# Layer statistics for the second attention and the local transformer, taken per group of four batches behind each group's update of X

## The edit

Statistics of the second attention are taken at the end of `expert_ffn`, group by group, behind the group's update of X, and those of the local transformer at the end of each `back(q)` of the second attention. The semaphores for this belong to the whole program, so that the next block can wait on them. In the second attention, groups 0 and 1 are normalized at the start, groups 2 and 3 between `front(q + 1)` and `back(q)`.

```diff
+def ln_part_dve(dve, c, ln, X, q):
+    stats_done, ln_step, _ = ln
+    at = range(QUAD * q, QUAD * q + QUAD)
+    for b in at:
+        dve.bn_stats(c.stats[:, b, :], X[:, b, :]).then_inc(stats_done, 1)
+    dve.wait_ge(stats_done, 2 * QUAD * q + QUAD)
+    for b in at:
+        dve.bn_aggr(c.meanvar[:, b, :], c.stats[:, b, :]).then_inc(stats_done, 1)
+    dve.wait_ge(stats_done, 2 * QUAD * q + 2 * QUAD)
+    at = slice(QUAD * q, QUAD * q + QUAD)
+    dve.tensor_scalar(c.vareps[:, at], c.meanvar[:, at, 1], LN_EPS, None, ALU.add).then_inc(ln_step, 1)
+
+def ln_part_pool(pool, c, ln, q):
+    _, ln_step, rstd_done = ln
+    at = slice(QUAD * q, QUAD * q + QUAD)
+    pool.wait_ge(ln_step, q + 1)
+    pool.tensor_tensor(c.rstd[:, at], c.vareps[:, at], c.minus_half[:, at], ALU.pow).then_inc(rstd_done, 1)
...
 # expert_ffn, GpSimd, behind the issue of all gathers
+            for q in range(QUADS):
+                ln_part_pool(pool, c, c.ln2, q)
 # expert_ffn, VectorE, in the loop over the groups, behind the update of X
-            dve.wait_ge(x_step, 2 * B)
+                dve.wait_ge(x_step, QUAD * TOPK * (q + 1))
+                ln_part_dve(dve, c, c.ln2, X, q)
...
 # second_attention, GpSimd
-            ln_rstd_pool(pool, c, ln_step, rstd_done)
+            for q in range(QUADS):
+                ln_part_pool(pool, c, c.ln3, q)
 # second_attention, VectorE
-            ln_stats_dve(dve, c, stats_done, ln_step, X)
-            dve.wait_ge(rstd_done, 2)
-            for b in range(B):
-                dve.tensor_scalar(xn[:, b, :], X[:, b, :], c.meanvar[:, b, 0:1], c.rstd[:, b:b + 1],
-                                  ALU.subtract, ALU.mult).then_inc(xn_done, 1)
+            def normalize(q):
+                dve.wait_ge(c.ln2[2], q + 1)
+                for b in range(QUAD * q, QUAD * q + QUAD):
+                    dve.tensor_scalar(xn[:, b, :], X[:, b, :], c.meanvar[:, b, 0:1], c.rstd[:, b:b + 1],
+                                      ALU.subtract, ALU.mult).then_inc(xn_done, 1)
+
+            normalize(0)
             dve.wait_ge(ld, 80)
+            normalize(1)
...
                 dve.tensor_tensor(xq, proj[:, :, :], xq, ALU.add).then_inc(x_done, 1)
+                dve.wait_ge(x_done, q + 1)
+                ln_part_dve(dve, c, c.ln3, X, q)
 
             front(0)
             for q in range(QUADS):
                 if q + 1 < QUADS:
                     front(q + 1)
+                if q + 2 < QUADS:
+                    normalize(q + 2)
                 back(q)
...
 # local_transformer, GpSimd
-            ln_rstd_pool(pool, c, ln_step, rstd_done)
 # local_transformer, VectorE
-            ln_stats_dve(dve, c, stats_done, ln_step, X)
-            dve.wait_ge(rstd_done, 2)
+            dve.wait_ge(c.ln3[2], QUADS)
```

More of the change, by code:

```diff
@@ L101, in __init__ @@
         self.minus_half = sb("minus_half", [P, B])
+        sem = lambda name: ctx.enter_context(nc.semaphore(name))
+        self.ln2 = [sem("ln2_" + n) for n in ("stats_done", "ln_step", "rstd_done")]
+        self.ln3 = [sem("ln3_" + n) for n in ("stats_done", "ln_step", "rstd_done")]
     def sem(self, name):
@@ L706, in second_attention @@
         ld = sem("ld")
-        stats_done, ln_step, rstd_done, xn_done = sem("stats_done"), sem("ln_step"), sem("rstd_done"), sem("xn_done")
+        xn_done = sem("xn_done")
         tx_done, tc_done, xnT_ready, ctxT_ready = sem("tx_done"), sem("tc_done"), sem("xnT_ready"), sem("ctxT_ready")
@@ L938, in local_transformer @@
         ld_c, ld_attn, ld_ffn = sem("ld_c"), [sem("ld_attn0"), sem("ld_attn1")], [sem("ld_ffn0"), sem("ld_ffn1")]
-        stats_done, ln_step, rstd_done = sem("stats_done"), sem("ln_step"), sem("rstd_done")
         zeroed, tab_done, ln_out = sem("zeroed"), sem("tab_done"), sem("ln_out")
```

## What the kernel has to compute

```python
def _layernorm(x, axis=-1, eps=1e-05):
    m = jnp.mean(x, axis=axis, keepdims=True)
    v = jnp.var(x, axis=axis, keepdims=True)
    return (x - m) / jnp.sqrt(v + eps)

x = x + L0_xattn(_layernorm(x), ctx)      # 16 heads
x = x + L0_ffn(_layernorm(x))             # 8 experts, top 2, sorted rows
x = x + L1_xattn(_layernorm(x), ctx)      # (xn + softmax(q k^T) v) Wo^T + bo, per batch
x = x + L1_ffn(_layernorm(x))             # 6 layers of local attention and a gated ffn
```

## Where the time went without the edit

| what | value |
|---|---|
| time, median of 3 | 2133.21 us |
| profiled execution | 2132.29 us, span 2130.5 us, granted TensorE clock 0.946 |
| busy share of the span | PE 87%, DVE 77%, POOL 70%, ACT 65% |
| second attention, first to last work | 360.70 to 436.07 us |
| local transformer, first work | 436.57 us |

### One profiled run, no edit

The page is one execution under the profiler, slowest core; times in us unless marked ns, Lnnn a source line. Parts: engine busy times, 40 slices in busy tenths (PEclk is TensorE's granted clock), DMA queues, the critical chain, the costliest instruction groups (busy, mean ns, idle before and its releaser), DMA issues.

```text
span 2130.5 us, 71958 instructions
## 1 busy us (share of the span) xinstructions
PE 1855.3 (87%) x30452; PEld 1315.9 (62%) x30452; DVE 1650.8 (77%) x2699; ACT 1381.2 (65%) x2428; POOL 1494.7 (70%) x715
## 2 busy tenths in 40 slices
PE   6992480748999999999999999999999999999996
PEld 4662250525666766666766666676676766666675
DVE  6883013458888888888888988888888888888884
ACT  3660120226777777777777777777777777777774
POOL 0002305038888888888888888888888888888893
PEclk9995695759999999999999999999999999999999
DMA  1001232012221112211122111221111211111111
GB/s 41 8 4 34 68 100 64 0 60 64 55 53 36 40 43 63 55 37 39 34 71 53 39 37 35 75 52 37 34 41 49 74 39 35 40 35 41 41 41 26
DMA packets 122702, 95.70 MB, mean 45 GB/s; under 512 B 43809, under 2 KB 112802, under 8 KB 122402
## 3 DMA queue, kind: packets, MB, share of 16 engines
q1 hardware_dynamic: 120354, 87.11, 16.1%
q0 software_dynamic: 2048, 4.20, 0.7%
HBM read 29.39 MB, written 5.24 MB: 16 GB/s over the span
## 4 chain that ended last, share of the span: by engine, by line
PE 58%; ACT 13%; DVE 3%; issue 3%; POOL 2%; DMA 0%; SPq 0%; DVEq 0%; POOLq 0%; ACTq 0%
PE d_psQK L1484 16%; PE d_psM L1581 8%; PE d_psV L1547 6%; PE d_psV L1496 5%; PE d_psT L1526 4%; PE d_psS L1567 4%; PE d_psT L1505 3%; PE d_psT L1516 3%; PE d_psM L1619 3%; ACT L1386 3%; ACT d_gate L1386 3%; ACT d_qT L1365 2%; ACT d_sq L1355 2%; PE d_psM L1606 2%; PE d_psT L1547 2%
## 5 line engine op out<-in xcount | busy, mean ns | idle before, releaser
L1093 POOL TENSOR_TENSOR d_rn<-d_ss,d_mhalf 128x16 f32<-128x16 f32 x192 | 559.4, 2914 | 59.7 <-DVE d_ss L1202 58.3
L1085 POOL TENSOR_TENSOR d_ts<-d_raw,d_tab 128x1024 f32<-128x1024 f32 x192 | 503.6, 2623 | 65.3 <-ACT d_raw L1335 65.2
L1113 POOL TENSOR_TENSOR d_sd<-d_sd,d_rden 128x512 f32<-128x512 f32 x192 | 322.4, 1679 | 105.8 <-DVE d_rden L1179 105.8
L1484 PE MATMUL d_psQK<-d_w_qkv,d_xsT 128*128 128x512 f32 x768 | 378.2, 615 | 4.1 <-ACT d_xsT L1322 2.4
L1194 DVE TENSOR_TENSOR d_tc<-d_psQK,d_tab 128x1024 f32<-128x1024 f32 x192 | 234.9, 1223 | 109.3 <-ACT d_raw L1335 109.1
L1335 ACT ACTIVATE d_raw<-d_psQK 128x1024 f32<-128x1024 f32 x192 | 196.8, 1025 | 105.0 <-PE d_psQK L1484 103.9
L1202 DVE TENSOR_REDUCE d_ss<-d_sq 128x16 f32<-128x1024 f32 x192 | 233.1, 1214 | 13.3 <-ACT d_sq L1355 13.2
L1186 DVE SCALAR_TENSOR_TENSOR d_qr<-d_rn,d_rs 128x1024 f32<-128x1024 f32 x192 | 234.7, 1223 | 6.4 <-POOL d_rn L1093 6.4
L1209 DVE TENSOR_TENSOR d_rs<-d_tc,d_ts 128x1024 f32<-128x1024 f32 x192 | 233.8, 1218 | 0.6 <-POOL d_ts L1085 0.3
L1355 ACT ACTIVATE d_sq<-d_raw 128x1024 f32<-128x1024 f32 x192 | 202.7, 1056 | 4.7 <-ACT d_raw L1335 0.4
L1496 PE MATMUL d_psV<-d_w_qkv,d_xsT 128*128 128x512 f32 x384 | 202.9, 610 | 0.0
(11 more groups left out here) (193 smaller groups left out, 4353.8 us busy)
## 6 DMA issues: line engine op xcount, KB each, us to landing
d_vm<-d_v SPq DMA_DIRECT2D x384, 64.0 KB, 2.2
d_vs<-d_v SPq DMA_DIRECT2D x384, 64.0 KB, 2.1
d_w_qkv<-in_L_ffn_Wqkv SPq DMA_DIRECT2D x36, 256.0 KB
b_w<-in_L_ffn_W SPq DMA_DIRECT2D x16, 256.0 KB, 3.2
d_w<-in_l_w SPq DMA_DIRECT2D x18, 192.0 KB
d_w_o<-in_l_wo SPq DMA_DIRECT2D x12, 256.0 KB
d_xs<-d_Y SPq DMA_DIRECT2D x48, 64.0 KB, 2.1
d_xs<-d_Y SPq DMA_DIRECT2D x48, 56.0 KB, 2.1
```

Source lines behind the costliest of these rows:

```text
L1085: pool.tensor_tensor(ts[:, i % 2, :, :].rearrange("p (a h) d -> p a h d", a=2), raw[:, i % 2, :, :].rearrange("p (a h) d -> p a h d", a=2) ...
L1093: pool.tensor_tensor(rn[:, i % 2, :], ss[:, i % 2, :], mhalf[:, :], ALU.pow).then_inc(rn_done, 1)
L1113: pool.tensor_tensor(e, e, rden[:, i % 2, :].unsqueeze(2).to_broadcast([P, UH, KEYS]), ALU.mult)\
L1484: mm = pe.matmul(psQK[:, qk, :], xsT[:, n % 2, :], w_qkv[:, l % 2, at:at + UH * DH], start=True, stop=True)
```

## A guess before measuring

The prediction saw the change act at two seams between blocks, each bounded by what is ready last. Its terms, 2.2 + 1.6 + 2.6 - 7.2, gave -0.8 us, or 2132.4; it predicted 2132 us, 2126 to 2138.

## On the chip

Run time stayed within half a per cent, up by 0.3%.

The changed kernel took 2139.72 us (median of 18 runs, 2131.40 to 2145.22), the kernel before 2131.62 us (18 runs, 2126.91 to 2141.75). The ratio is 1.003, with a 95% interval of 1.0018 to 1.0042: slower by 3.8 to 9.0 us. (The two medians alone give 1.0038, inside that interval.) The forecast was 2132 us, 2126 to 2138.

What follows compares the result with a forecast made beforehand.

Steps and rivals of the forecast that it cites:

- The expert block was to end 2.5 us later: End of the expert block: last group's statistics 1.2 us, GpSimd's power for four columns 1.0 us, with handovers 2.5 us.
- The second attention's loads were to shift with the block: Start of the second attention: loads issued at the block's start shift with it, first matmul about 2.2 us later.
- Statistics and normalizing inside the second attention were to cost 1.6 us: Inside the second attention: statistics ahead of context copies 0.5 to 0.8 us each, 1.3 together; normalizing between adds 0.3.
- The end of the second attention was to be held back by 2.6 us: End of the second attention: statistics and power behind group 3 hold the block's end back by 2.6 us.
- The first projection of the local transformer was to win 7.2 us: Start of the local transformer: projection waits only for weights, transfers ended at about 445.6, instead of 453.08; 7.2 us gained.
- The sum, -0.8 us: Whole kernel: 2.2 + 1.6 + 2.6 - 7.2, or -0.8 us, giving 2132.4 us, no change.
- The pipeline behind was to pass on to the end what is won: Behind the local transformer's first projection: the pipeline passes the 7.2 us gained there on to the end.
- The strongest way to slower: Both block ends and context copies: power nearly 2.9 us, each copy waits 1.4; some 5 us more, 2137.5; slower 0.1.

## Afterwards

### Why the prediction was wrong

The main cause of the measured slowdown is the drain with which GpSimd ends the block that holds the gathers. A drain is an instruction of the engine's queue at the end of a block, and no engine begins the next block before all have ended this one. Here it ends 5.3 us behind GpSimd's last instruction. In the kernel before that was the issue of the last gather, at 355.15 us, so the drain ran beside the last update of X and was over at 360.46, 1.4 us behind that update. The change put a power on GpSimd behind the last group's statistics, at 359.67 to 360.68, and the drain ended at 365.99. The second attention began 6.5 us later, counted from the last gather's issue. With the four powers alone moved into the next block, everything else of the change kept, the ratio to the kernel before was 0.9985 (0.9972 to 0.9998) in place of 1.003; with nothing of the change but one 0.11 us memset on GpSimd behind the last update of X, it was 1.0027 (1.0011 to 1.0042).

Step by step:

- The expert block was to end 2.5 us later. This step failed, and cost the forecast most: 3.2 us of the 4.8 by which its sum missed at the first projection of the local transformer. The forecast took VectorE's last update as what ended the block and added 1.2 us of statistics and 1.0 us of power. Both sizes were fair: the statistics took 1.5 us from the first to the last, the power 1.01. But the end belonged to GpSimd, whose idle 5.55 us were in the trace of the kernel before, ended by its own queue. Measured: 6.5 us.
- The second attention's loads were to shift with the block. This held: the first transpose waited for the load of the output bias. The loads were there 1.1 us earlier within the block than TensorE's start had been, where the forecast gave them 0.3, so of 6.5 us 5.4 were left (14.58 to 20.01 us behind the last gather's issue); the forecast was 2.2.
- Statistics and normalizing inside the second attention were to cost 1.6 us. This had the waits right and the size roughly. From the first transpose to the last update both profiles of the changed kernel took 66.6 us, those of the kernel before 66.3 and 64.3: 1.3 us against their mean. But the 66.3 came at a granted clock of 0.71 and the 64.3 at 0.74, and the changed kernel had 0.73; against the profile with the nearer clock it is 2.3 us.
- The end of the second attention was to be held back by 2.6 us. This held: 2.92 us from the last update to the next block's first load, against 0.50.
- The first projection of the local transformer was to win 7.2 us. That was too much; 5.2 were won in the mean of two profiles each. That the weights would end the wait was right. Their landing was misread: the row of transfers covers 20 us from 436 in 40 slices and is filled up to the 24th, which ends at 448, not at 445.6 (from which, moreover, the projection at 453.08 is 7.5 us away, not 7.2). In the four profiles of the two kernels the last transfer ended 10.5 to 11.1 us into the block, and the changed kernel's projections came at 10.97 and 11.27.
- The sum, -0.8 us, should have been 5.43 + 1.29 + 2.42 - 5.15, or 4.0 us, at the first projection (means of two profiles each), and 5.3 us against the profile of the kernel before with the nearer clock. Both lie inside the interval of the timed ratio, 3.8 to 9.0 us. What the local transformer adds behind it differs between executions of one program: from the first projection to the end it took 1677.4 and 1679.9 us in the kernel before, 1681.6 and 1678.4 in the changed one. Whether any of the rest of the 6.4 us (0.3% of 2132) belongs to the change is open.
- The pipeline behind was to pass on to the end what is won. This fits within the intervals, which is a loose test. Counted from the last gather's issue to the first projection, against the mean of two profiles of the kernel before (96.66 us, from 97.92 and 95.39), the changed kernel with the powers in the next block stood at -3.1 us and timed at 0.9985 (-3.2 us of 2133); the local transformer's statistics alone, -0.6 and 0.9999 (-0.2); the second attention's alone, +2.8 and 1.0017 (+3.6); the kernel before with the late memset, +2.9 and 1.0027 (+5.8, 2.3 to 9.0). Moving the powers won 9.6 us by the two ratios (1.0030 less 0.9985), 7.1 at the first projection and 5.7 at the first transpose; that what lies beyond the 5.7 comes from the powers is not shown.
- The strongest way to slower was named as dear powers and waiting copies, with weights that land later beside them. The powers cost 1.01 us each, and the copies made TensorE wait under 1 us each. The weights did land later than the forecast had read; the drain, which cost most, was not among the ways named.

The issue of a gather and its data must be told apart to see the seam. In the kernel before the last issue ended at 355.15, and the update that needs its data began at 356.75. The Trainium skill ("Perfetto Trace Analysis", DMA Instruction — SWDGE (GPSIMD)) says the recorded end of such an instruction is the end of writing descriptors, not of moving the data; this trace agrees, with 1.6 us between the two.

### What to carry to other kernels

At a block's end, ask of every engine when it ends, its drain included, and not only of the one that did the last useful work; here GpSimd's idle 5.55 us ahead of its next instruction, ended by its own queue, was the row to read. An engine that drains slowly should be given its last work early: small work that it must do behind another engine's last step is cheaper at the start of the next block, if that block waits for loads anyway (here the four powers took 4.04 us there, and the first transpose came 14.31 us behind the last gather's issue, against 14.58 in the kernel before). And count the slices of a transfer row before putting a time on its end.

### What the runs showed of the hardware

GpSimd's drain took 5.3 us behind its last instruction in the block with the gathers, in all eight profiles, be that last instruction a gather's issue, a power or a memset, and under 0.1 us in the second attention, where GpSimd issues no transfers. Why it takes that long was not tried.

GpSimd's power took 0.70 us for two columns, 1.01 for four and 2.9 for sixteen, so that splitting one of sixteen into four of four costs 4.04 us in place of 2.9.

TensorE's granted clock fell from 2.4 to 1.2 GHz in the sparsely filled last part of the local transformer at 2123.7 us in one profile of the kernel before and at 2108.2 in the other, and the part behind the 189th of that stage's 192 units took 77.2 and 81.6 us. In the second attention the same two profiles had a granted clock of 0.71 and 0.74, and took 66.3 and 64.3 us from the first transpose to the last update of X. The Trainium skill ("TensorE: Matmul & The Clock Gate", Part 1) says that the watch on the engine's activity runs freely and does not start anew with the kernel; that one program gave falls at two different times agrees with it, though it does not prove it.
